# Loading, turning and projecting the first half of x earlier in a patch-depool and mixture-of-experts kernel

## What was changed

The first half of x is loaded ahead of both halves of the context, the second half after them. TensorE transposes that first half ahead of the boundary count and projects it ahead of the row broadcasts. ScalarE copies it ahead of the squares of the context. VectorE takes its row statistics ahead of `bound` and its moments ahead of `pick`. GpSimd scales both halves of the patches ahead of the first power. The first group of fillers has two matmuls where it had four.

```diff
-WARM = (4, 9, 4)
+WARM = (2, 9, 4)
...
             sp.dma_start(mask_i[:], mask_t).then_inc(mask_in, 16)
+            sp.dma_start(x_sb[:, seqs(0), :], xv[:, seqs(0), :]).then_inc(x_in[0], 16)
             for h in range(HALVES):
                 sp.dma_start(ctx_sb[:, seqs(h), :], cv[:, seqs(h), :]).then_inc(ctx_half[h], 16)
-            for h in range(HALVES):
-                sp.dma_start(x_sb[:, seqs(h), :], xv[:, seqs(h), :]).then_inc(x_in[h], 16)
+            sp.dma_start(x_sb[:, seqs(1), :], xv[:, seqs(1), :]).then_inc(x_in[1], 16)
...
             for h in range(HALVES):
                 scale_patches(h)
+            for h in range(HALVES):
                 patch_rms(h)
...
+            copy_xt(0)
             squares(0)
             squares(1)
-            copy_xt(0)
...
+            dve.wait_ge(x_in[0], 16)
+            stats_at = row_stats(x_sb, 0, 0)
             dve.wait_ge(count_ready, 1)
             chain(nc.vector.tensor_scalar(bound[:], ps_u[1][0:B, 0:S], 1.0, None, ALU.min))
...
+            moments(0, 0, stats_at)
             for h in range(HALVES):
                 dve.wait_ge(plug_bc, h + 1)
                 nc.vector.tensor_scalar(pick[:, cols(h)], ps_out[h][0:PL, :], p1[:], None, ALU.is_equal
                                         ).then_inc(pick_ready, 1)
-            for h in range(HALVES):
-                dve.wait_ge(x_in[h], 16)
-                moments(0, h, row_stats(x_sb, 0, h))
+            dve.wait_ge(x_in[1], 16)
+            moments(0, 1, row_stats(x_sb, 0, 1))
...
-            pe.wait_ge(seq_ready, 1)
-            for b in range(B):
-                pe.wait_ge(hit_ready, b // HB + 1)
-                last = nc.tensor.matmul(ps_u[1][0:B, 0:S], seq_cols[:, b, :], hit[:, b, :],
-                                        start=(b == 0), stop=(b == B - 1))
-            last.then_inc(count_ready, 1)
-
...
+            turn_x(0)
+            pe.wait_ge(seq_ready, 1)
+            for b in range(B):
+                pe.wait_ge(hit_ready, b // HB + 1)
+                last = nc.tensor.matmul(ps_u[1][0:B, 0:S], seq_cols[:, b, :], hit[:, b, :],
+                                        start=(b == 0), stop=(b == B - 1))
+            last.then_inc(count_ready, 1)
+
             pe.wait_ge(winc_ready, 1)
             pe.wait_ge(rtc_ready, 1)
+            project(0)
             pe.wait_ge(plug_ready, 1)
...
-            turn_x(0)
             mix_decays(0)
             mix_decays(1)
             turn_x(1)
-            project(0)
             project(1)
```

## The program it belongs to

```
# x (8, 128, 128), ctx (8, 120, 256), mask (8, 120), all 8 sequences at once
def xattn(embeds, patch_embeds, patch_lens, W_in, b_in, g_res, g_init):
    h = einsum('bld,ed->ble', rmsnorm(embeds, g_res), W_in) + b_in
    h_patch = rmsnorm(patch_embeds, g_init)[..., :128]
    # boundary_mask: 1 at cumsum(patch_lens) - 1; s: decaying scan over patches
    plug = clip(cumsum(boundary_mask, axis=1) - 1, 0, plen - 1)
    return s[arange(bsz)[:, None], plug] + h

x = x + xattn(layernorm(x), ctx, mask, W_in, b_in, g_res, g_init)
# ffn: router over 8 experts, the best 2 of each token, Wd @ (relu(Wg t) * (Wu t))
x = x + ffn(layernorm(x), Wr, Wg, Wu, Wd)
```

## Where the time went without the edit

| | |
|---|---|
| time, median of 3 runs | 115.69 us (115.37 to 115.75) |
| the profiled execution's own time | 113.98 us |
| its span in the profile | 112.3 us |
| mean granted TensorE clock, share of full speed | 0.951 |
| PE busy | 87.8 us (78%) |
| PEld busy | 83.1 us (74%) |
| POOL busy | 57.0 us (51%) |
| DVE busy | 50.3 us (45%) |
| ACT busy | 40.9 us (36%) |

### One profiled run, no edit

The page is one execution under the profiler, slowest core; times in us unless marked ns, Lnnn a source line. Parts: engine busy times, 40 slices in busy tenths (PEclk is TensorE's granted clock), DMA queues, the critical chain, the costliest instruction groups (busy, mean ns, idle before and its releaser), DMA issues.

```text
span 112.3 us, 2288 instructions
## 1 busy us (share of the span) xinstructions
PE 87.8 (78%) x744; PEld 83.1 (74%) x744; DVE 50.3 (45%) x160; ACT 40.9 (36%) x119; POOL 57.0 (51%) x72
## 2 busy tenths in 40 slices
PE   0459999857998789999999999999999999700000
PEld 0448997536997579999999999999999999600000
DVE  5759699779952133333333333333333333600291
ACT  3287803199752033333333333333333333100260
POOL 7459900640007777777777777777533333340000
PEclk9999999999999999999999999999999999995555
DMA  2984999616054447678886998877766100003613
GB/s 64 264 343 88 356 385 420 254 16 197 0 187 126 159 149 274 197 159 242 282 279 127 194 347 237 277 255 220 242 197 222 42 24 16 0 0 118 255 73 114
DMA packets 7172, 20.78 MB, mean 185 GB/s; under 512 B 1542, under 2 KB 1930, under 8 KB 7033
## 3 DMA queue, kind: packets, MB, share of 16 engines
q1 hardware_dynamic: 5161, 17.41, 45.8%
q0 software_dynamic: 1440, 2.50, 10.3%
q10 hardware_dynamic: 560, 0.73, 1.9%
HBM read 18.53 MB, written 2.56 MB: 188 GB/s over the span
## 4 chain that ended last, share of the span: by engine, by line
PE 68%; DVE 13%; DMA 9%; issue 4%; ACT 2%; POOL 1%; POOLq 0%; ACTq 0%; DVEq 0%
PE ps_g L838 18%; PE ps_u L845 18%; PE ps_out L859 16%; DMA y_back<-y_d 4%; DMA tok<-tok_d,get_at 3%; PE ps_out L825 2%; DMA y_d<-y_sb,put_at 2%; PE ps_x L784 2%; PE ps_x L712 2%; PE ps_g L745 2%; PE ps_x L768 2%; PE ps_x L821 2%; DVE o_sb L705 1%; DVE pick_slot L606 1%; PE ps_u L726 1%
## 5 line engine op out<-in xcount | busy, mean ns | idle before, releaser
L376 POOL DMA_INDIRECT y_d<-y_sb,put_at x23 | 22.6, 984 | 17.1 <-ACT y_sb L456 13.4
L370 POOL DMA_INDIRECT tok<-tok_d,get_at x21 | 20.9, 995 | 15.7 <-DVE get_at L663 9.6
L838 PE MATMUL ps_g<-tok_t,w_ring 128*128 128x128 f32 x184 | 24.7, 277 | 1.2 <-DVE tok_t L592 1.2
L859 PE MATMUL ps_out<-wd_all,hid_t 128*128 (+1 forms) x184 | 24.5, 276 | 1.0 <-ACT y_sb L456 1.0
L592 DVE COPY tok_t<-ps_out 128x128 f32<-128x128 f32 x21 | 6.1, 292 | 40.7 <-PE ps_out L825 40.7
L845 PE MATMUL ps_u<-tok_t,w_ring 128*128 128x128 f32 x184 | 24.3, 275 | 0.0
L838 PEld LDWEIGHTS ps_g<-tok_t,w_ring 128*128 128x128 f32 x184 | 22.4, 192 | 1.9 <-DVE tok_t L592 1.8
L859 PEld LDWEIGHTS ps_out<-wd_all,hid_t 128*128 128x128 f32 x184 | 22.4, 192 | 1.4 <-issue 0.7
L845 PEld LDWEIGHTS ps_u<-tok_t,w_ring 128*128 128x128 f32 x184 | 22.4, 192 | 0.0
L436 ACT ACTIVATE relu_g<-ps_g 128x512 f32<-128x512 f32 x23 | 13.7, 597 | 19.1 <-PE ps_g L838 19.1
L671 DVE TENSOR_TENSOR hid_t<-relu_g,ps_u 128x512 f32<-128x512 f32 x23 | 15.6, 678 | 3.0 <-PE ps_u L845 3.0
(11 more groups left out here) (130 smaller groups left out, 93.6 us busy)
## 6 DMA issues: line engine op xcount, KB each, us to landing
w_ring<-w_gate_up SPq DMA_DIRECT2D x23, 512.0 KB, 3.8
wd_all<-w_down SPq DMA_DIRECT2D x1, 2048.0 KB, 7.7
ctx_sb<-ctx_rows SPq DMA_DIRECT2D x2, 512.0 KB, 5.0
x_sb<-x_rows SPq DMA_DIRECT2D x2, 256.0 KB, 5.8
tok_d<-xr SPq DMA_DIRECT2D x2, 256.0 KB, 3.3
y_back<-y_d SPq DMA_DIRECT2D x1, 512.0 KB, 4.6
y_back<-y_d ACTq DMA_DIRECT2D x1, 512.0 KB, 5.0
out<-o_sb SPq DMA_DIRECT2D x2, 256.0 KB, 2.0
```

The costliest lines, as they stand in the source:

```text
L370: nc.gpsimd.indirect_dma_start(out=tok[:, j, :], out_offset=None, in_=tok_d, in_offset=bass.IndirectOffsetOnAxis(ap=get_at[:, j:j + 1], ax ...
L376: nc.gpsimd.indirect_dma_start(out=y_d, out_offset=bass.IndirectOffsetOnAxis(ap=put_at[:, j:j + 1], axis=0), in_=y_sb[:, j, :], in_offset= ...
L838: last = nc.tensor.matmul(ps_g[j % 2][:, c * P:(c + 1) * P], w_ring[:, j % RING, c * P:(c + 1) * P], tok_t[:, j % 3, :], start=True, stop= ...
L859: last = nc.tensor.matmul(ps_out[1][:, 0:D], hid_t[:, j % 2, c * P:(c + 1) * P], wd[:, c * D:(c + 1) * D], start=(c == 0), stop=(c == FC - 1))
```

## Measured

The kernel now needs 1.2% more time.

The changed kernel took 116.81 us (median of 20 executions, 115.11 to 118.48); the kernel before took 115.03 us on the same chip (20 executions, 113.90 to 115.97). The ratio is 1.012, with a 95% interval of 1.008 to 1.016: the change made the kernel slower, by about 1.4 us. Ratios leave disturbed executions out, so they need not be the quotient of two medians.

What follows compares the result with a forecast made beforehand. TensorE's program order was taken to bound the front from 7.92 to 17.09 us. 1.97 us moved, less 0.5, 0.6 and 0.2, left 0.6; with 0.43 for fillers, the router starts about 1.0 us earlier: 114.7 us, range 114.1 to 115.4.

Steps and rivals of the forecast that it cites:

- 1.97 us of transposes and projection: Broadcasts to depool: the change moves out 1.04 us of transposes and about 0.93 us of projection; not all is kept.
- later broadcasts: Start of the row broadcasts: perhaps 0.2 us later than before.
- The work that stays behind keeps its pace: Second projection and depool: unstated assumption, no term for slower pace; one projection half counted at about 0.93 us.
- a way to be slower: Router or first tiles: fewer fillers and new gaps lower the clock, about 116.8 us; chance of slower 0.11.
- TensorE will wait 0.5 us for the comparison and 0.6 us for the copy: Comparison and second projection: VectorE's added work costs some 0.5 us, the copy no longer covered about 0.6 us.
- The moved work mostly falls into idle time: Ahead of the broadcasts: x there near 5 us, so moved work mostly fills TensorE's 1.16 us idle time.
- Two fillers less are worth 0.43 us: Ahead of x1's transposes: x1's first half ready at about 16.4 us, fillers held TensorE until 17.09; gain 0.43 us.

## Looking back

### Why the prediction was wrong

The forecast was 114.7 us, 1.0 us faster; the kernel became about 1.4 us slower (116.81 us, ratio 1.012). The main cause is the new order of TensorE's work, with ScalarE's copy that goes with it. With that order alone put back, and all the rest of the change kept, the ratio was 0.9997 (0.996 to 1.003), so the order costs about 1.2%.

The forecast took 1.97 us of transposes and projection out of the stretch from the broadcasts to the depool, gave 1.3 us of it back (0.5 and 0.6 us for two waits, 0.2 us for later broadcasts) and so had the depool end about 0.6 us earlier. In the profiles it ended 2.59 us later, at 18.82 us where it had ended at 16.23.

- **"The work that stays behind keeps its pace."** This is the step that failed. The sum had no term for it: a falling clock was named only as a way to be slower, was put down to the missing fillers and was placed in the router or the first tiles. It came earlier, and not from the fillers: two fillers fewer alone made the kernel faster (0.991). In the changed kernel the granted clock was 0.50 from about 11.5 to 18.3 us, and in that stretch the second projection took 2.08 us instead of about 0.93 and the depool 3.04 instead of 1.79. That is 2.40 us, more than the whole loss.
- **"TensorE will wait 0.5 us for the comparison and 0.6 us for the copy."** The kind was right, the size wrong: 1.12 and 1.36 us, 1.38 us more than forecast. The first grew because a 128x4 variance scaling on VectorE took 1.08 us instead of 0.17 while GpSimd scaled patches; the second because the context landed at 8.0 us instead of 5.96 and the copy stands behind a scaling that needs it. None of these alone is the cause: with the variance scaling moved behind the comparison the ratio stayed at 1.012, with GpSimd's old order at 1.017, and the late context in the old TensorE order cost nothing (0.998).
- **"The moved work mostly falls into idle time."** This mostly held, but one price was wrong. The projection of the first half was priced at 0.93 us, half of 1.85 us for both halves, a price from a stretch at full pace (after 12.6 us). In its new place, at 6.68 us, it took 1.78 us, and 1.63 to 2.08 us in the five other kernels that have it there. TensorE is at the low level early in this kernel, and this work then costs up to double. Most of that was absorbed: the broadcasts started 0.48 us later, 0.2 us had been forecast.
- **The balance** from the start of the broadcasts to the end of the depool, by the two profiles: 8.31 us before (7.92 to 16.23), 10.42 us after (8.40 to 18.82). Gone: 1.04 us of transposes, 0.93 us of projection, and 0.8 us net from broadcasts, decays and the second transposes, at a faster clock for a while. Come in: 2.48 us of waits and 2.40 us of half pace in the second projection and the depool. The sum is +2.1 us, and the broadcasts start 0.48 us later. Two fillers fewer give 0.43 us of it back. These two executions differ by 2.2 us, more than the 1.4 us of the ratio.
- **"Two fillers less are worth 0.43 us."** The sign was right; alone they gave 0.9% (0.5 to 1.2%), about 1.0 us. With TensorE's old order and the rest of the change this gain was not there (0.9997), so some 0.9% may go to the new orders of the loads, VectorE and GpSimd; that is not tested.

Shown by experiment is that TensorE's and ScalarE's order, together, is the cause. That the half pace carries most of it is read from the profiles, and those of the other kernels agree. With TensorE's old order (the kernel before, the new loads alone, two fillers fewer alone, the order put back) the full level began between 11.4 and 13.2 us and held past the depool. With the new order and no added fillers (four kernels) the second projection ran at the low level each time, in 2.07 or 2.08 us. In three of these the level had fallen at 11.2 to 12.2 us; in the fourth, with the boundary count ahead of the transposes (ratio 1.034), it had not risen before 18.95 us. So what they share is the low level in that stretch, and a fall after a stand-still isn't needed for it. Fillers in the waits, or from the start, gave executions from 113.6 to 117.7 us and so did not settle by themselves how much of the loss the clock is. Putting only the projection back, without the transposes, was not tried.

### What to carry to other kernels

Before moving matmuls into idle time near the start of a kernel, price them by the matmuls that already run there, not by a later stretch: here the same projection cost 0.93 us late and about 2 us early. And work that fills a gapless stretch of TensorE does more than take its own time: taken out, it left two waits on other engines and a slow clock behind, and cost more than it had.

### What the runs showed of the hardware that was not expected

The granted-clock column can show 1.00 while TensorE runs at half pace. In the kernel with fillers from the start the column is 1.00 from 8.40 to 15.60 us. Yet the same 512-column filler took about 0.46 us each at 10 us (six in 2.75 us by the chain of waits) and 0.215 us each after 14.7 us (nine in 1.94 us). The kernel before has the same: each 512-column matmul of the decays took 0.43 us between 10.0 and 11.7 us under a column of 1.00; one of them took 0.23 us at 10.44 us in the changed kernel with GpSimd's old order. By their pace these are the levels of 1.2 and 2.4 GHz (512 columns in 0.43 and 0.215 us). The traces show why: their clock records begin only with the full level, at 12.5 us in the kernel before, at 8.0 us in the changed kernel and at 14.2 us with fillers from the start, which is where the pace changes. Ahead of the first record the column prints 1.00. So at the start the pace of one form of matmul tells the level, and the column does not. The Trainium skill, TensorE: Matmul & The Clock Gate, warns in "Seeing it yourself" that the recorded clock events have been observed to be unreliable on trn2. No run here shows that: the records that the traces have agree with the pace.

When the level rises differed a lot: at 8.0 us in the changed kernel, 12.5 us in the kernel before, 14.2 us with fillers from 1.49 us on, without a break that the timeline shows, and 18.95 us with the count ahead of the transposes. The Trainium skill, same page, "What's actually happening", has the low level as the default that activity releases. The low start agrees; why the rise came only after 12.7 us of work with the fillers from the start is open. The level differs between executions of one kernel as well: of 25 executions of the kernel before on one chip, the 11 with a mean granted clock of 0.951 to 0.956 had a median of 114.17 us, the 14 with 0.928 to 0.942 one of 115.04 us.

A small VectorE instruction can be held by GpSimd: 128x4 elements took 1.08 us beside GpSimd's scaling of the patches and 0.16 us when moved away from it. It ended at 9.36 us, just behind the first scaling (9.34 us), and in three other kernels, in which it took 0.84 to 0.91 us, it also ended 0.02 to 0.03 us behind it; so it looks held until that instruction ends, and not slowed. The Trainium skill, GPSIMD Engine Reference, "1. Specifications", says that GpSimd shares its SBUF interfaces with VectorE, with contention for VectorE instructions in a 2-port perf mode or with two SBUF inputs. A hold agrees with that; in which mode this instruction, with one input, ran is shown by no run.
